# Waits between scatters of rows in layer 1, and new ends of the expert and combine phases, in a two-layer gated attention and mixture-of-experts kernel

## The diff under test

In layer 1 each scatter waits until the one in front of it has landed, but not in the last two sequences. Nine of layer 0's 65 clears move from the SyncE queue to indirect DMAs on GpSimd, at the first sequence. The block of layer 1 ends without a drain of GpSimd. TensorE runs 70 transposes at the end of layer 1 and 20 at the start of the experts whose results nothing reads. The combine stage becomes the end of the expert stage: the residual rows `x3` are loaded in the first tiles of the experts, the results go to 14 buffers of one token (in the memory of the expert weights) in place of 8 buffers of two, VectorE sums one token at a time, and the last store is in two halves.

```diff
@@ layer0_phase
                 def body(i, par, first, last):
...
-                    clear(i * (2 * CAP))
-                    clear(i * (2 * CAP) + CAP)
+                    if not isinstance(i, int):
+                        clear(i * (2 * CAP))
+                        clear(i * (2 * CAP) + CAP)
...
-                clear(E * CAP)
...
+                    if first:
+                        pool.wait_ge(nowhere_made, 2)
+                        pool.wait_ge(rows_known, 2)
+                        for n in range(9):
+                            nc.gpsimd.indirect_dma_start(rows_d, bass.IndirectOffsetOnAxis(ap=by_pool[:, n:n + 1], axis=0),
+                                                         nowhere[:], None).then_inc(cleared_by_pool, 16)
@@ layer1_phase
-        with nc.Block() as block:
+        with nc.Block(no_gpsimd_drain=True) as block:
...
+                pe.wait_ge(weighted, NB)
+                for _ in range(70):
+                    pe.transpose(bank[0][:, :P], ident[:], ident[:])
...
-                def scatter(ks):
+                def scatter(p, ks):
                     for k in ks:
+                        if p < NB - 2:
+                            wait(pool, scattered, 16 * (TOP_K * p + k))
                         nc.gpsimd.indirect_dma_start(rows_d, bass.IndirectOffsetOnAxis(ap=ids[:, k:k + 1], axis=0),
                                                      rows[:, k, :], None).then_inc(scattered, 16)
@@ expert_phase
+        got = [of([P, 2, RUN + GAP]) for of in (in_wup, in_wdn) for _ in range(EACH)]
+        GOT = len(got)
...
-                tiles(load)(nc.sync)
+                for b in range(TURN):
+                    load(b, b)
+                    g = b - (TURN - OWN // GROUP)
+                    if g >= 0:
+                        sp.dma_start(x3[:, g, :RUN], x3_rows[:, g]).then_inc(x3_here, 16)
+                with nc.sync.Fori(1, N // TURN) as m:
+                    for b in range(TURN):
+                        load(m * TURN + b, b)
+                for b in range(RES):
+                    sp.wait_ge(res_out[b], 16 * (N // RES))
+                for n in range(OWN):
+                    wait(sp, added, n - GOT + 1)
+                    sp.dma_start(got[n % GOT][:, :, :RUN], results[:, n]).then_inc(arrived[n % GOT], 16)
...
+                for _ in range(20):
+                    pe.transpose(bank[6][:, :P], ident[:], ident[:])
...
-def combine_phase(nc, t, results_d, x3_d, out):
...
```

More of the change, by code:

```diff
@@ L436, in layer0_phase @@
         assert E == 2 * NB
+        by_pool = es.enter_context(nc.sbuf_tensor("cleared_rows", [P, 9], I32))
+        rows_known, cleared_by_pool = sem("rows_known"), sem("cleared_by_pool")
         prob = sb("prob", [NQ, RING, KC * P])
@@ L502, in body @@
                         store(i - 1)
-                    clear(i * (2 * CAP))
-                    clear(i * (2 * CAP) + CAP)
+                    if not isinstance(i, int):
+                        clear(i * (2 * CAP))
+                        clear(i * (2 * CAP) + CAP)
                 sp.wait_ge(nowhere_made, 2)
-                clear(E * CAP)
                 walk(nc.sync, NB, body)
                 store(NB - 1)
-                sp.wait_ge(cleared, 16 * (E + 1))
+                sp.wait_ge(cleared, 16 * (E - 8))
                 sp.wait_ge(stored, 16 * NB)
@@ L956, in _ @@
                 nc.gpsimd.memset(nowhere[:, D:D + 1], float(NB * NQ * TOP_K)).then_inc(nowhere_made, 1)
+                nc.gpsimd.iota(by_pool[:, 0:4], pattern=[[CAP, 4]], base=0, channel_multiplier=1).then_inc(rows_known, 1)
+                nc.gpsimd.iota(by_pool[:, 4:9], pattern=[[CAP, 5]], base=(E - 4) * CAP, channel_multiplier=1).then_inc(rows_known, 1)
                 before(0, 0)
@@ L966, in _ @@
                 power(stats[:, 1, :], NB - 1, y_stats, y_rstd)
+                pool.wait_ge(cleared_by_pool, 16 * 9)
 def layer1_phase(nc, t, w, bank, x1pre_d, rows_d, x3_d, wdn, wup, table_d, table, beyond, in_wq):
@@ L1826, in after @@
                         weighted_rows(p - 1)
-                        scatter(range(TOP_K))
+                        scatter(p - 1, range(TOP_K))
                     fill(p)
@@ L1846, in _ @@
                 weighted_rows(p - 1)
-                scatter(range(TOP_K // 2))
+                scatter(p - 1, range(TOP_K // 2))
                 power(stats[:, 1, :], p, y_stats, y_rstd)
-                scatter(range(TOP_K // 2, TOP_K))
+                scatter(p - 1, range(TOP_K // 2, TOP_K))
                 wait_kept(pool, p, H)
@@ L1863, in _, with expert_phase @@
                 pool.wait_ge(scattered, 16 * TOP_K * NB)
-def expert_phase(nc, t, w, bank, rows_d, results_d, table, beyond, wup, wdn):
-    D = t["x"].shape[2]
+def expert_phase(nc, t, w, bank, rows_d, results_d, x3_d, out, table, beyond, hid, wup, wdn):
+    NB, NQ, D = t["x"].shape
     E = t["L1_ffn_W_up"].shape[0]
@@ L1886, in expert_phase @@
         xr, xrT = sb("xr", [P, RB, D + 2]), sb("xrT", [P, 2, D])
-        hid, hidT = sb("hid", [P, 2, P]), sb("hidT", [P, 2, P])
+        hidT = sb("hidT", [P, 2, P])
         res = sb("res", [P, RES, D])
@@ L1894, in expert_phase @@
         ident = w["ident"]
+        OWN = NB * NQ // P
+        RUN, GAP = 4 * D, 8
+        GROUP = RUN // D
+        assert OWN * P == NB * NQ and OWN % GROUP == 0 and TOP_K * D == 2 * RUN
+        in_wup, in_wdn = pieces(wup), pieces(wdn)
+        EACH = E * D // (2 * (RUN + GAP))
+        got = [of([P, 2, RUN + GAP]) for of in (in_wup, in_wdn) for _ in range(EACH)]
+        GOT = len(got)
+        x3 = sb("x3_in", [P, OWN // GROUP, RUN + GAP])
+        x3_here, written = sem("x3_here"), sem("written")
+        arrived = [sem(f"arrived{n}") for n in range(GOT)]
+        summed, added = sem("summed"), sem("added")
+        results = results_d.rearrange("(p t h k) d -> p t h (k d)", p=P, t=OWN, h=2)
+        groups = "b q d -> (b q d)"
+        x3_rows = x3_d.rearrange(groups).rearrange("(p g r) -> p g r", p=P, r=RUN)
+        out_rows = out.rearrange(groups).rearrange("(p g r) -> p g r", p=P, r=RUN)
         def tiles(body):
@@ L2025, in _ @@
                 tiles(body)(nc.vector)
+                dve.wait_ge(x3_here, 16 * (OWN // GROUP))
+                for n in range(OWN):
+                    one = got[n % GOT]
+                    dve.wait_ge(arrived[n % GOT], 16 * (n // GOT + 1))
+                    nc.vector.tensor_tensor(one[:, 0, :RUN], one[:, 0, :RUN], one[:, 1, :RUN], ALU.add).then_inc(summed, 1)
+                    dve.wait_ge(summed, 3 * n + 1)
+                    nc.vector.tensor_tensor(one[:, 0, :2 * D], one[:, 0, :2 * D], one[:, 0, 2 * D:RUN], ALU.add).then_inc(summed, 1)
+                    dve.wait_ge(summed, 3 * n + 2)
+                    nc.vector.tensor_tensor(one[:, 0, :D], one[:, 0, :D], one[:, 0, D:2 * D], ALU.add).then_inc(summed, 1)
+                    to = x3[:, n // GROUP, n % GROUP * D:(n % GROUP + 1) * D]
+                    dve.wait_ge(summed, 3 * n + 3)
+                    nc.vector.tensor_tensor(to, to, one[:, 0, :D], ALU.add).then_inc(added, 1)
             @block.scalar
@@ L2050, in _ @@
                 keep_result(N - 1, RB - 1)
-def combine_phase(nc, t, results_d, x3_d, out):
[L2056 to L2105, removed]
-                for g in range(OWN // GROUP):
[L2107 to L2111, removed]
@@ new lines, in _ @@
+                half = GROUP // 2
+                for g in range(OWN // GROUP):
+                    if g < OWN // GROUP - 1:
+                        act.wait_ge(added, (g + 1) * GROUP)
+                        act.dma_start(out_rows[:, g], x3[:, g, :RUN]).then_inc(written, 16)
+                    else:
+                        for a in range(2):
+                            act.wait_ge(added, g * GROUP + (a + 1) * half)
+                            act.dma_start(out_rows[:, g, a * half * D:(a + 1) * half * D],
+                                          x3[:, g, a * half * D:(a + 1) * half * D]).then_inc(written, 16)
@@ L2114, in build_kernel @@
+                act.wait_ge(written, 16 * (OWN // GROUP + 1))
 def build_kernel(nc, t, out):
@@ L2137, in build_kernel @@
             table = in_wq([1, table_d.shape[0] * 2]).bitcast(I32)
-            beyond = in_wq([P, table_d.shape[0]])
+            beyond, hid = in_wq([P, table_d.shape[0]]), in_wq([P, 2, P])
             layer1_phase(nc, t, w, bank, x1pre_d, rows_d, x3_d, wdn, wup, table_d, table, beyond, in_wq)
-            expert_phase(nc, t, w, bank, rows_d, results_d, table, beyond, wup, wdn)
-        combine_phase(nc, t, results_d, x3_d, out)
+            expert_phase(nc, t, w, bank, rows_d, results_d, x3_d, out, table, beyond, hid, wup, wdn)
 _INS = ['x', 'ctx_512', 'g_xattn', 'g_ffn', 'L0_xattn_Wq', 'L0_xattn_bq', 'L0_xattn_Wk', 'L0_xattn_bk', 'L0_xattn_Wv',
```

## What the kernel has to compute

```python
# x: (32, 112, 256), ctx_512: (32, 375, 128)
x = x + tanh(g_xattn[0]) * L0_xattn(layernorm(x), ctx_512, ...)   # 16 heads of 16
x = x + tanh(g_ffn[0])   * L0_ffn(layernorm(x), ...)              # gated recurrence over the 32 sequences
x = x + tanh(g_xattn[1]) * L1_xattn(layernorm(x), ctx_512, ...)   # 16 heads of 64
x = x + tanh(g_ffn[1])   * L1_ffn(layernorm(x), ...)
# L1_ffn:
shared = silu(xf @ Ws_up) @ Ws_down
aff = xf @ centroids.T
_, idx = top_k(aff + expert_biases, 8)
w = sigmoid(take_along_axis(aff, idx, axis=1)); w = w / (w.sum(axis=1) + 1e-08)
routed[t] = sum over the 8 experts e of idx[t]: w[t, e] * (silu(xf[t] @ W_up[e]) @ W_down[e])
return shared + routed
```

## Where the time went without the edit

| What | Value |
|---|---|
| Time, median of 3 runs | 2978.03 us (2977.36 to 2979.24) |
| The profiled execution: its own time, its span | 2970.57 us, 2968.8 us |
| Busy: TensorE, VectorE, ScalarE, GpSimd | 2496.6, 1735.6, 1488.4, 721.0 us (84, 58, 50, 24%) |
| Layer 1, 900 to 2100 us: TensorE busy, granted clock | 1059.46 of 1200 us, 0.93 |
| One scatter of layer 1, from issue to landing: least, median, most | 2.3, 2.8, 7.1 us |
| TensorE (L1270) waiting for VectorE's `oT` (L1496), 900 to 2300 us | 162.8 us in 29 waits, longest 5.8 us |
| Sequence shown below: its first scatter; the row numbers of the next | 1508.58 us; 1542.21 us |

### Its profile

The page is one execution under the profiler, slowest core; times in us unless marked ns, Lnnn a source line. Parts: engine busy times, 40 slices in busy tenths (PEclk is TensorE's granted clock), DMA queues, the critical chain, the costliest instruction groups (busy, mean ns, idle before and its releaser), DMA issues. The chain is left out here.

```text
span 2968.8 us, 63239 instructions
## 1 busy us (share of the span) xinstructions
PE 2496.6 (84%) x19920; PEld 1824.0 (61%) x19921; DVE 1735.6 (58%) x5431; ACT 1488.4 (50%) x4483; POOL 721.0 (24%) x852
## 2 busy tenths in 40 slices
PE   6999999999979889889898898888988588888840
PEld 4777777777746656556565565655655466666730
DVE  5777777777735656556565565555655544444438
ACT  3777667776625545545454454544554233333320
POOL 1000000000001232221322313223122455555530
PEclk9999999999979999999999999999999799999975
DMA  3111111111040111110111101111011544444449
GB/s 118 34 34 34 34 34 35 38 37 34 26 139 18 31 33 29 32 41 28 33 33 36 34 28 33 37 32 33 28 33 57 157 138 141 139 140 141 136 157 370
DMA packets 149622, 203.88 MB, mean 69 GB/s; under 512 B 23769, under 2 KB 113259, under 8 KB 149363
## 3 DMA queue, kind: packets, MB, share of 16 engines
q1 hardware_dynamic: 119058, 132.08, 14.9%
q0 software_dynamic: 26112, 59.02, 5.9%
q10 hardware_dynamic: 4192, 9.44, 0.8%
HBM read 118.21 MB, written 90.61 MB: 70 GB/s over the span
## 5 line engine op out<-in xcount | busy, mean ns | idle before, releaser
L1371 ACT ACTIVATE wup<-bank,nmax 112x375 f32<-112x375 f32 x512 | 296.7, 585 | 115.9 <-DVE nmax L1475 114.6
L1934 POOL DMA_INDIRECT expert_results<-res,dest x288 | 280.1, 973 | 235.3 <-ACT res L2038 150.9
L691 ACT ACTIVATE prob<-bank,nmax 112x375 f32<-112x375 f32 x512 | 292.1, 591 | 9.9 <-DVE nmax L774 7.8
L1475 DVE TENSOR_REDUCE nmax<-bank 112x1 f32<-112x375 f32 x512 | 257.9, 541 | 37.9 <-PE bank L1167 37.8
L774 DVE TENSOR_REDUCE nmax<-bank 112x1 f32<-112x375 f32 x512 | 259.6, 539 | 27.8 <-PE bank L525 27.7
L1816 POOL DMA_INDIRECT expert_rows<-rows,ids x248 | 237.3, 957 | 78.5 <-issue 69.3
L2038 ACT ACTIVATE res<-bank,xr 128x256 f32<-128x256 f32 x288 | 136.5, 474 | 237.8 <-PE bank L1966 170.9
L1789 POOL TENSOR_TENSOR stats<-stats,neg_half 112x1 f32<-112x1 f32 x64 | 35.6, 557 | 897.5 <-DVE stats L1506 895.2
L1167 PE MATMUL bank<-wup 64*112 64x375 f32 x1024 | 234.1, 583 | 2.8 <-ACT wup L1371 2.8
L1237 PE MATMUL bank<-wup,wk 128*128 128x375 f32 x512 | 232.4, 538 | 2.9 <-DVE wup L1545 1.6
L1496 DVE TENSOR_TENSOR oT<-bank,rT 128x224 f32<-128x224 f32 x128 | 49.7, 389 | 296.6 <-remote 210.0
(11 more groups left out here) (241 smaller groups left out, 5389.0 us busy)
## 6 DMA issues: line engine op xcount, KB each, us to landing
xr<-expert_rows SPq DMA_DIRECT2D x288, 129.0 KB
got<-expert_results SPq DMA_DIRECT2D x28, 1024.0 KB, 20.6
expert_rows<-nowhere SPq DMA_DIRECT2D x65, 129.0 KB, 2.8
wdn<-in_L_ffn_W_down_dram SPq DMA_DIRECT2D x8, 1024.0 KB, 11.9
x_and_h_in<-stage SPq DMA_DIRECT2D x32, 224.0 KB, 2.4
xt<-x_and_h_in SPq DMA_DIRECT2D x32, 224.0 KB, 2.9
expert_results<-res,dest POOLq DMA_INDIRECT x288
ctxn<-in_ctx_dram SPq DMA_DIRECT2D x32, 128.0 KB
```

The lines of the kernel that those rows point to most:

```text
L691: nc.scalar.activation(prob[:, n % RING, :NK], s_bank[r][:NQ, :NK], ACT.Exp, bias=nmax[:, r:r + 1], accum_out=rsum[:, par, h:h + 1]).then_ ...
L1371: nc.scalar.activation(prob[:, n % RING, :NK], s_bank[r][:NQ, :NK], ACT.Exp, bias=nmax[:, r:r + 1], accum_out=rsum[:, par, n:n + 1]).then_ ...
L1475: nc.vector.tensor_reduce(nmax[:, r:r + 1], s_bank[r][:NQ, :NK], AX, ALU.max, negate=True).then_inc(maxed, 1)
L1934: nc.gpsimd.indirect_dma_start(results_d, bass.IndirectOffsetOnAxis(ap=dest[:, n % DEST:n % DEST + 1], axis=0), res[:, n % RES, :], None, ...
```

## Forecast, written ahead of the run

The prediction took layer 1 to be bound by TensorE, except in one hole per sequence. Its terms summed as 2978 - 163 - 40 - 15 + 9 = 2769 us, given as 2770 us, between 2725 and 2890 us.

## Measured

Change in run time: -7.3%.

The kernel takes 2758.6 us (median of 9 runs, 2743.2 to 2766.8) against 2973.1 us before (10 runs): a ratio of 0.9269, 95% interval 0.9248 to 0.9290. The profiled execution took 2755.25 us, its span is 2753.5 us.

A forecast was written before the change was run, and what follows sets the result against it.

The forecast's parts named there:

- the hole comes from the train and goes with the waits: Layer 1: TensorE's 29 holes, 5.6 us each, come from the train of eight scatters and go: 163 us saved.
- the clock behind it: Layer 1, after each hole: of the granted clock's loss, about 2 us a sequence, some 40 us come back.
- it takes one scatter at a time: Layer 1: signals seem held while several scatters are under way; with the waits only one is under way at a time.
- the longer train just fits: Layer 1: eight scatters take some 24 us instead of 11, landing before the next row numbers are written; no cost.
- The end of the kernel: After the last scatter: 5 us saved without the barrier, 10 us by earlier residual rows and a shorter tail.
- The small costs: Nine clears on GpSimd may open a 6 us hole in layer 0; added transposes may hold the experts' start 3 us.
- The way to the other side: Layer 1: signals held while any scatter is under way; hole grows 12 us in 29 sequences, about 3310 us; slower 0.07.

## Afterwards

### Why the prediction was right

The main cause is the long unbroken train of scatters. Before, eight indirect DMAs were issued 1.25 us apart in each layer-1 sequence. From about 5 us into such a train, VectorE and ScalarE were kept waiting for products that TensorE had finished by the profile's modelled ends, and TensorE then waited for them: 162.8 us in 29 sequences. With the waits between scatters alone, and nothing else of the change, the kernel took 2782.6 us against 2990.8 us; with everything but the waits it took 2979.2 us, and TensorE's waits were back (167.1 us in 29).

- **That the hole comes from the train and goes with the waits** was right, and so was its size. I gave 163 us for the hole and 40 us for the clock behind it; 29 sequences became 7.27 us shorter each, 211 us in all. The 40 us were a guess: the rows that I named, 0.35 of six microseconds in 29 sequences, come to 61 us; 211 less 163 leaves 48 us. The granted clock from 900 to 2000 us rose from a mean of 0.93 to 1.00. Before, in the five microseconds that begin 11.5 us after a train's first scatter, TensorE ran at 0.50 to 0.70 behind 29 holes, so mostly at the lower level, and at 0.90 behind the last.
- **That it takes one scatter at a time** was how I read it ("while several scatters are under way"), and too strong. With scatters in pairs the kernel took 2781.2 us, and with a single wait in the middle of the eight 2785.7 us, both as good in sum as a wait ahead of each: their sequences are 0.4 and 0.8 us longer, but they lose nothing at the end of layer 1. Trains of six are not good enough: with the single wait after the second scatter it took 2913.5 us, and after the sixth 2904.4 us. What matters is the length of the train, between four and six scatters 1.25 us apart.
- **That the longer train just fits** held in 29 of 30 trains, and by luck as far as its price goes. The landing times of 2.3, 2.8 and 7.1 us that stand in the table of the kernel before for a scatter of layer 1 are those of layer 0's 65 clears on the SyncE queue, which write the same table; the profile has no landing time for these scatters. With the waits, one scatter begins about 2.86 us after the one in front, so 2.8 us was near. In the train that begins at 1501.76 us of the kernel after, eight take 22.9 us (eight times 2.8 is 22.4 us, and not the 24 that I wrote), and the next row numbers are written 3.5 us later. I had put one price on all trains. In the thirtieth, the loads of the expert weights run beside the scatters, two landings are waited for 3.96 and 5.83 us in place of 1.9, and VectorE waits 15.66 us to write the next row numbers: 14 us lost up to the experts, nearly all of it a term that I had not seen. With the waits alone it is 14 us as well.
- **The end of the kernel** came out near the forecast: 6.7 us in place of 5 between the last scatter and the first load of results, 11.7 us in place of 10 from there on.
- **The small costs** were smaller. The nine clears on GpSimd are a train of nine, and a hole opens there as I had said: TensorE stands for 2.69 and 1.60 us, and the kernel is 4.5 us longer up to layer 1 (I gave 6). The experts start 1.6 us later behind the last scatter (I gave 3), but then run 4.5 us shorter, which I had left out and which no run here explains.
- **The way to the other side**, signals held for as long as any scatter is under way, with 3310 us, did not come about: in the first 18.2 us of a train with waits TensorE is busy for 18.0 us.

The errors cancel: 8 us more in the steady sequences and about 12 us more from the stages around layer 1, against 14 us given back at its end. The sum was 2769 us and the time is 2758.6 us, from a base that itself came out at 2973.1 us in more runs, 5 us below the one that the sum began with.

What stays open is what is held. The ends of matmuls in the profile are modelled, so the trace can't tell a late release from a product that really ended late; nor does a run here show what fills up in a long train. Two things can be said. The loading of instructions is not under way in the hole: of the kernel before, from 1513 to 1521 us, the profile has no packets but those of the scatters,

```profile
q0 software_dynamic: 266, 0.61, 24.6%
```

And what comes late is TensorE's signal, not every signal: the trace's record of semaphore updates has TensorE's for the product that VectorE's `oT` waited 7.04 us for at 1519.99 us and none of TensorE's between 1514.20 us and then, while the landings of scatters are recorded all through that time, the last at 1520.00 us.

### What to carry to other kernels

When several engines stop together while GpSimd issues indirect DMAs back to back, and the profile names a release that no instruction explains, break the train with a wait on a landing; here one break in the middle of eight was worth 6.8%. Waits need not be many: each one makes the train longer, and a long train may meet a stretch of heavy loads, where its landings are slow (14 us were lost so with a wait ahead of every scatter, none with one in the middle). Find out with one run that moves the wait whether it is the number in a row or the place in the program that matters.

### What the runs showed of the hardware that was not expected

- Two trains of four indirect DMAs of 112 rows of 1,032 bytes, 1.25 us apart, cost a sequence 0.8 us (39.3 us against 38.5 with all waits); a train of six costs TensorE a hole of 3 us (2.9 and 3.0), one of eight 5.6 us.
- GpSimd waited 1.9 us for a scatter's landing in the quiet stretch, about 2.86 us from the start of one scatter to the start of the next; beside the loads of expert weights the wait was up to 5.8 us.

The Trainium skill, "DMA: Bandwidth & Descriptors", section "Anatomy of one DMA — SWDGE (gpsimd) path", gives a fixed 2.0 us, most of it the write's receipt, and the bytes at 436 GB/s for such a DMA; for the 115,584 bytes of one scatter that is an estimate of 2.3 us. The 2.86 us from one scatter to the next are 0.6 us more; they also contain the step from the landing to the start of the next scatter.
